# The order of TensorE's work in two attentions: planned by modelled clocks and a seeded search at build time

### Which function is being tuned?

```python
scores = jnp.einsum('bhqd,bhkd->bhqk', q, k) / math.sqrt(Hd)      # first attention
attn = jax.nn.softmax(scores + causal[None, None], axis=-1)
out = jnp.einsum('bhqk,bhkd->bhqd', attn, v)
...
scores = jnp.einsum('bqhd,bkhd->bhqk', q, k) * scale               # second attention
scores = jnp.where(causal[None, None], scores + bias[None], jnp.finfo(scores.dtype).min)
attn = jax.nn.softmax(scores, axis=-1)
out = jnp.einsum('bhqk,bkhd->bqhd', attn, v).reshape(B, S, H)
...
x = x + _layernorm(_L0_attn_ref(_layernorm(x), ...))
x = x + _layernorm(_L0_ffn_ref(_layernorm(x), ...))                # 16 experts, top 4
x = x + _layernorm(_L1_attn_ref(_layernorm(x), ...))
x = x + _layernorm(_L1_ffn_ref(_layernorm(x), ...))
```

### What was edited?

`plan` no longer interleaves by due times. `Clocks` models the times of TensorE, ScalarE and VectorE, of the slots and of the buffers, step by step. `merge` picks, at each step, among the next transpose, maxima, scores and values, by when each could start and by how long VectorE or ScalarE would have to wait for it. `plan` then moves single steps of that order by up to six places, 5000 times from a fixed seed, keeps a move if the modelled end is earlier (and, at first, some that are later), and returns the best order found with its slots. The steps themselves, their instructions and their waits are as they were.

```diff
 OFFSET = 16.0
 SLOTS = 3
-ROWS_AFTER = 3.6
-VALUES_TOGETHER = 2
 PROBS = 4
+STREAM, DRAIN, BACK, TURN, MASK_TURN, NEVER = 2.3e3, 0.21, 0.06, 0.11, 0.1, float("inf")
+EARLY_MAXIMA, EARLY_SCORES, SCORES_WEIGHT, VALUES_AT = (1.2, 0.58), (1.2, 0.31), (0.62, 1.1), (0.54, -0.07)
+VALUES_MOST, START_WEIGHT = 3, 4.5
+TRIES_OF_ORDER = 5000
 HALF = 4
...
+class Clocks:
+    def __init__(self, layer):
+        self.layer, self.tasks = layer, tasks_of(layer)
+        self.pe = self.act = self.dve = 0.0
+        self.free, self.users = [0.0] * SLOTS, [None] * SLOTS
+        self.low, self.rows, self.ready, self.used, self.sums, self.left = {}, {}, {}, {}, {}, {}
+        self.blocks, self.from_values = [], False
+        self.out, self.slot_of, self.before = [], {}, {}
+    def take(self, s):
+        slot = min(range(SLOTS), key=lambda each: self.free[each])
+        self.slot_of[s], self.before[s], self.users[slot] = slot, self.users[slot], s
+        return slot
+    def end(self):
+        return max(self.pe, self.act, self.dve)
+    def slot_free(self):
+        return max(self.pe, min(self.free) + BACK)
+    def pairs_cost(self, per, columns, masks):
+        turn = TURN if self.from_values else MASK_TURN if masks else 0.0
+        return per * (columns + masks) / STREAM + 0.03 + turn
+    def maximum(self, s):
+        masked, _, per, _, _, keys = maximum_units(self.layer, self.tasks[s[1]][1])[s[2]]
+        return self.pairs_cost(per, keys, masked * masked_keys(self.layer)), 2 * per * keys / 0.96e3 + 0.165
+    def score(self, s):
+        unit = score_units(self.layer, self.tasks[s[1]][1])[s[2]][s[3]]
+        _, q0, q1, diagonal = blocks_of(self.layer, self.tasks[s[1]][1])[unit[0]]
+        return self.pairs_cost(unit[2], q1 - q0, diagonal), 2 * unit[2] * (q1 - q0) * 0.84e-3 + 0.17
+    def score_start(self, s):
+        return max(self.slot_free(), self.rows[s[1]] if s[2:] == (0, 0) else 0.0)
+    def buffer_free(self, s):
+        if s[3] or len(self.blocks) < PROBS:
+            return 0.0
+        return self.used.get(self.blocks[-PROBS], NEVER)
+    def values_start(self, b):
+        before = self.left.get(b[0] - 2, 0.0 if b[0] < 2 else NEVER) if b[1] == 0 else 0.0
+        return max(self.pe, self.ready[b] + BACK, before + BACK)
+    def transpose_start(self, k):
+        return max(self.slot_free(), self.low[k] + BACK)
+    def step(self, s):
+        self.out.append(s)
+        k = s[1]
+        if s[0] == "M":
+            start, (cost, read) = self.slot_free(), self.maximum(s)
+            self.pe, self.from_values = start + cost, False
+            slot = self.take(s)
+            self.dve = max(self.dve, self.pe + DRAIN) + read
+            self.free[slot] = self.dve
+        elif s[0] == "F":
+            self.dve += 0.55
+            self.low[k] = self.dve
+        elif s[0] == "T":
+            self.pe, self.from_values = self.transpose_start(k) + 0.27, True
+            slot = self.take(s)
+            self.dve = max(self.dve, self.pe + DRAIN) + 0.2
+            self.free[slot] = self.dve
+            self.rows[k] = self.dve + 2.0
+        elif s[0] == "E":
+            start, (cost, read), buffer = self.score_start(s), self.score(s), self.buffer_free(s)
+            self.pe, self.from_values = start + cost, False
+            slot, b = self.take(s), s[1:3]
+            if s[3] == 0:
+                self.blocks.append(b)
+            self.act = max(self.act, self.pe + DRAIN, buffer) + read
+            self.free[slot] = self.ready[b] = self.act
+        elif s[0] == "V":
+            _, q0, q1, _ = blocks_of(self.layer, self.tasks[k][1])[s[2]]
+            start = self.values_start(s[1:])
+            self.pe = start + 4 * (q1 - q0) / STREAM + 0.015 + TURN * (not self.from_values)
+            self.from_values = True
+            self.used[s[1:]] = self.sums[k] = self.pe + 0.2
+        elif s[0] == "P":
+            slot = retired_by(self.layer, s[2])
+            if slot is not None and self.free[slot] != NEVER:
+                self.before[s], self.free[slot] = self.users[slot], NEVER
+            self.pe, self.from_values = self.pe + 1.8, True
+        else:
+            self.act = max(self.act, self.sums[k]) + 0.58
+            self.left[k] = self.act
+def projections_of(layer, k, n):
+    if k != len(tasks_of(layer)) - 1:
+        return []
+    if layer == 0:
+        return [("P", k, n - 2)] if n in (2, 3) else []
+    return {6: [("P", k, 1), ("P", k, 2)], 7: [("P", k, 3)]}.get(n, [])
+def merge(layer, order=None):
+    c = Clocks(layer)
+    tasks = c.tasks
+    maxima, scores, values, turns, outs = [], [], [], [], []
+    queues = {"M": maxima, "E": scores, "V": values, "T": turns}
+    for k, (g, qc) in enumerate(tasks):
+        maxima += [("M", k, i) for i in range(len(maximum_units(layer, qc)))] + [("F", k)]
+        scores += [("E", k, n, i) for n, units in enumerate(score_units(layer, qc)) for i in range(len(units))]
+    order = list(order) if order else None
+    while maxima or scores or values or turns or outs:
+        if maxima and maxima[0][0] == "F":
+            c.step(maxima.pop(0))
+            turns.append(("T", c.out[-1][1]))
+        while outs and (c.sums[outs[0][1]] <= c.act or not scores):
+            c.step(outs.pop(0))
+        offers = []
+        if turns:
+            start = c.transpose_start(turns[0][1])
+            offers.append((start, -2.0 if c.low[turns[0][1]] + BACK <= c.pe + 0.05 else 0.5, "T"))
+        if maxima:
+            start, (cost, _) = c.slot_free(), c.maximum(maxima[0])
+            offers.append((start, c.dve - (start + cost + DRAIN) - EARLY_MAXIMA[layer], "M"))
+        if scores and scores[0][1] in c.rows and c.buffer_free(scores[0]) < NEVER:
+            start, (cost, _) = c.score_start(scores[0]), c.score(scores[0])
+            waits = max(c.act, c.buffer_free(scores[0])) - (start + cost + DRAIN)
+            offers.append((start, (waits - EARLY_SCORES[layer]) * SCORES_WEIGHT[layer], "E"))
+        if values and c.values_start(values[0][1:]) < NEVER:
+            offers.append((c.values_start(values[0][1:]), VALUES_AT[layer] if len(values) <= VALUES_MOST else -1.5, "V"))
+        if not offers:
+            outs and c.step(outs.pop(0))
+            continue
+        _, _, taken = min(offers, key=lambda offer: START_WEIGHT * (offer[0] - c.pe) + offer[1])
+        if order:
+            taken = order.pop(0)
+            if taken not in [offer[2] for offer in offers]:
+                return None
+        s = queues[taken].pop(0)
+        c.step(s)
+        qc = tasks[s[1]][1]
+        if s[0] == "E" and s[3] == len(score_units(layer, qc)[s[2]]) - 1:
+            values.append(("V", *s[1:3]))
+            for p in projections_of(layer, *s[1:3]):
+                c.step(p)
+        if s[0] == "V" and s[2] == len(blocks_of(layer, qc)) - 1:
+            outs.append(("O", s[1]))
+            if layer == 1 and s[1] == len(tasks) - 1:
+                c.step(("P", s[1], 0))
+    return c
+@lru_cache(None)
 def plan(layer):
-    tasks = tasks_of(layer)
...
+    best = merge(layer)
+    order = [s[0] for s in best.out if s[0] in "MEVT"]
+    draw = np.random.RandomState(layer)
+    last, warm = best.end(), TRIES_OF_ORDER
+    current = last
+    for left in range(warm, 0, -1):
+        at, by = draw.randint(len(order)), draw.choice([-6, -4, -3, -2, -1, 1, 2, 3, 4, 6])
+        to = min(max(at + by, 0), len(order) - 1)
+        other = order[:at] + order[at + 1:]
+        other.insert(to, order[at])
+        if other == order:
             continue
...
+        c = merge(layer, other)
+        if c is None:
             continue
...
+        end = c.end()
+        if end < current or draw.rand() < np.exp((current - end) / (0.4 * left / warm + 0.01)):
+            order, current = other, end
+            if end < last:
+                best, last = c, end
+    return best.out, best.slot_of, best.before
```

More of the change, by code:

```diff
@@ L11 @@
 from contextlib import ExitStack
+from functools import lru_cache
 import numpy as np
@@ L147, in retired_by @@
     return ({0: 2, 1: 2} if layer == 0 else {1: 2, 2: 2, 0: 1}).get(i)
-def maximum_cost(layer, qc, i):
-    _, _, per, _, _, keys = maximum_units(layer, qc)[i]
-    return 2 * per * keys / 0.96e3 + 0.15
-def plan(layer):
-    tasks = tasks_of(layer)
[L159 to L188, removed]
@@ new lines, in plan @@
+@lru_cache(None)
+def plan(layer):
+    best = merge(layer)
[9 more added lines that the diff above has]
+        if other == order:
@@ L189, in plan @@
             continue
-        delayed.append(s)
-        if s[0] != "E":
+        c = merge(layer, other)
+        if c is None:
             continue
[L193 to L267, removed]
@@ L268, in plan @@
-    return out, slot_of, before
+        end = c.end()
[4 more added lines that the diff above has]
+    return best.out, best.slot_of, best.before
 def sandwich(nc, io, out):
```

### What does the profiler show before the change?

One profiled execution on the slowest core, in us unless ns is written; L12 is line 12 of the kernel. 1 busy time (PEld: TensorE's weight loads), 2 busy tenths in 40 slices (PEclk: granted clock), 3 DMA queues, 4 the chain that ended last, 5 costly groups with the idle time before them and its releaser, 6 DMA issues.

```text
span 432.7 us, 6595 instructions; the slowest of 8 cores (424.3 to 432.7 us)
## 1 busy us (share of the span) xinstructions
PE 348.8 (81%) x2661; PEld 200.5 (46%) x2661; DVE 252.4 (58%) x431; ACT 163.5 (38%) x218; POOL 78.3 (18%) x150
## 2 busy tenths in 40 slices
PE   0699859978687988887989999993976798879934
PEld 0355535544333342343767775582443444444623
DVE  1755696779777666315325733344359767872363
ACT  1153405653556556475111123200420446557022
POOL 4648140211010103223121200001000000000074
PEclk9999977999899898899999999997895699998968
DMA  7142000000000601000857410000020000000001
GB/s 185 49 112 80 1 4 2 16 17 14 2 17 3 183 3 50 18 14 16 269 89 245 126 36 2 0 2 0 0 50 0 2 3 2 3 3 2 2 1 48
DMA packets 14908, 18.07 MB, mean 42 GB/s; under 512 B 4269, under 2 KB 10221, under 8 KB 14878
## 3 DMA queue, kind: packets, MB, share of 16 engines
q1 hardware_dynamic: 13214, 15.48, 12.8%
q0 software_dynamic: 1664, 2.17, 2.1%
HBM read 15.22 MB, written 0.66 MB: 37 GB/s over the span
## 4 chain that ended last, share of the span: by engine, by line
PE 59%; DVE 25%; DMA 4%; issue 4%; ACT 4%; POOL 3%; SPq 1%; POOLq 0%; DVEq 0%
DVE tops L1066 19%; PE psum L1022 12%; PE psum L1425 7%; PE psum L825 7%; PE psum L965 5%; PE psum L1009 5%; PE psum L842 4%; PE psum L988 4%; PE psum L1443 4%; PE psum L870 3%; ACT prob L1043 3%; PE psum L1228 2%; DMA x<-in_x 2%; POOL rstd L446 1%; PE psum L811 1%
## 5 line engine op out<-in xcount | busy, mean ns | idle before, releaser
L1066 DVE TENSOR_REDUCE tops<-psum 128x2 f32<-128x1024 f32 (+3 forms) x120 | 132.7, 1148 | 42.0 <-PE psum L988 41.7
L1043 ACT ACTIVATE prob<-psum 128x1024 f32<-128x1024 f32 (+3 forms) x128 | 111.4, 895 | 114.9 <-PE psum L1009 113.6
L1009 PE MATMUL psum<-qT,kT 64*128 64x512 f32 (+7 forms) x320 | 59.3, 405 | 8.2 <-DVE tops L1066 5.4
L988 PE MATMUL psum<-kT,qT 64*128 64x512 f32 (+3 forms) x288 | 61.0, 451 | 5.3 <-DVE tops L1066 3.6
L1022 PE MATMUL psum<-prob,val 128*32 128x512 f32 (+7 forms) x640 | 60.8, 502 | 0.0
L965 PE MATMUL psum<-earlier_queries,eyes 64*128 64x128 bf16 (+2 forms) x384 | 28.4, 227 | 15.9 <-DVE tops L1066 9.9
L445 POOL TENSOR_SCALAR shifted<-moments 128x1 f32<-128x1 f32 (+2 forms) x23 | 5.5, 241 | 191.3 <-DVE moments L432 190.7
L988 PEld LDWEIGHTS psum<-kT,qT 64*128 64x128 f32 x288 | 29.2, 209 | 21.1 <-issue 8.9
L1009 PEld LDWEIGHTS psum<-qT,kT 64*128 64x128 f32 x320 | 29.3, 196 | 15.6 <-DVE tops L1066 8.7
L1100 POOL DMA_DIRECT2D norm<-heads x32 | 15.9, 502 | 110.0 <-ACT heads L1052 110.0
L965 PE MATMUL psum<-later_keys,eyes 64*128 64x256 bf16 (+2 forms) x288 | 29.7, 288 | 7.1 <-DVE tops L1066 3.6
(11 more groups left out here) (115 smaller groups left out, 415.1 us busy)
## 6 DMA issues: line engine op xcount, KB each, us to landing
prob<-in_w_in SPq DMA_DIRECT2D x14, 256.0 KB, 3.4
prob<-in_w_down SPq DMA_DIRECT2D x14, 128.0 KB, 4.0
w_qkv<-in_w_qkv SPq DMA_DIRECT2D x2, 768.0 KB, 8.2
w_qkv<-in_w_in SPq DMA_DIRECT2D x6, 256.0 KB, 4.5
x<-in_x SPq DMA_DIRECT2D x2, 512.0 KB, 7.4
norm<-heads POOLq DMA_DIRECT2D x32, 32.0 KB, 1.8
scratch<-in_w_down SPq DMA_DIRECT2D x8, 128.0 KB, 5.2
normT<-inverses POOLq DMA_DIRECT2D x4, 256.0 KB, 5.0
```

Of the source, the lines that this page charges most:

```text
L988: last = nc.tensor.matmul(psum[:, slot_bank(s) + half, (a - a0) * keys:(a - a0 + 1) * keys], qT[halves[half], g, qc, a, j * P:(j + 1) * P] ...
L1009: last = nc.tensor.matmul(psum[:, slot_bank(s) + half, (a - a0) * (q1 - q0):(a - a0 + 1) * (q1 - q0)], kT[halves[half], g, a, kb * P:(kb + ...
L1043: nc.scalar.activation(prob[:, v % PROBS, a0:a0 + per, :, 0:q1 - q0].rearrange("p a h q -> p h a q"), psum[:, slot_bank(s):slot_bank(s) + ...
L1066: nc.vector.reduce_max(tops[:, k, 0 if masked else 1, :, a0:a0 + per, j], psum[:, slot_bank(s):slot_bank(s) + 2, 0:per * keys] .rearrange( ...
```

### How long did it take before?

| what | us |
|---|---|
| median of 3 runs | 431.91 |
| lowest and highest of them | 431.0, 449.75 |
| the profiled execution, its own time | 434.51 |
| span of its slowest core (core 3) | 432.7 |
| spans of all cores | 424.3 to 432.7 |
| busy in the span: TensorE | 348.8 (81%) |
| VectorE | 252.4 (58%) |
| ScalarE | 163.5 (38%) |

### Did it help?

The kernel now needs 3.3% less time.

The changed kernel takes 417.56 us (median of 4 runs, 415.88 to 420.06) against 431.91 us before on the same chip (median of 3 runs, 431.0 to 432.85). The ratio is 0.967, with a 95% interval from 0.960 to 0.975: faster by 3.3%, 14.4 us.

What follows compares the result with a forecast made beforehand. TensorE's idle time, 30.8 us in four stages of both attentions, was taken to bound the gain; about 40% of it, 8 to 9 us in the first and 3 in the second, 12 in all, gave 420 us, range 410 to 430.

Steps and rivals of the forecast that it cites:

- The mechanism: Both attentions: no engine is full, the loss is in the order; placing units by starving reader and splitting value pairs recovers it.
- the sum: Whole kernel: 8 to 9 us from the first attention and 3 from the second, 12 in all, giving 420 us.
- The loss is in the order, and VectorE runs dry behind two values in one piece: First attention: two value blocks take 1.85 us in one piece between VectorE's turns; its waits for maxima come to 28.4 us.
- Each unit is placed by which reader would starve: Both attentions: the change places units by which of VectorE or ScalarE would starve, removing no arithmetic; no separate size given.
- TensorE's idle time bounds the gain (30.8 us in four stages of the two attentions), and about 40% of it goes: TensorE's idle time: 13.0, 5.8 and 4.4 us in the first attention, 7.6 in the second; about 40% goes.
- 8 to 9 us in the first attention, 3 in the second, 12 in all: Both attentions: the predicted gain, taken as about 40% of TensorE's 30.8 us of idle time.
- The first term: First attention: a predicted gain of 8 to 9 us.
- The gain reaches the end: After the attentions: what follows waits on the last heads, so the 12 us should reach the kernel's end.
- More changes between values and the rest would cost 0.05 us at each of 250 units and could give back 12 us: TensorE's fixed order: stalls would give 432 us or, with more waits, 436; within 2% 0.32, slower by over 2% 0.08.
- The other half of that rival: TensorE's fixed order: waits the model places wrongly stall it; a few more would give 436 us; no separate chance given.
- The search on a model whose costs fit the rows: Order of both attentions: the search uses fitted costs, 0.905 us for a 512-column value, half of 1.85; no separate gain given.

### Why was the prediction right?

The forecast was 420 us, within 410 to 430, and the time is 417.56. The mechanism held. That the figure came so close is in part luck: the gain of the two attentions was put too low by about 5 us, and some 3 us of what the choice brings were lost again by the search, for which the sum had no term.

**The main cause.** Before, TensorE waited for a PSUM slot that VectorE held, then worked on values, which need no slot, while VectorE ran dry. The change puts single values into those waits. TensorE's waits for VectorE's reductions in the first attention fell from 16.8 to 4.1 us, VectorE's waits for maxima from 28.4 to 12.2 us, and that attention from 145.1 to 132.6 us. With the values alone moved into slot waits, and maxima, scores and transposes in their old order, the kernel took 422.2, 422.5 and 427.5 us against 434.47 (ratio 0.976, interval 0.968 to 0.983), and the first attention 136.5 us: 8.6 of the 12.5 us, about two thirds. The rest goes with choosing among transposes, maxima and scores as they can start. The run that keeps their old order still waits 8.4 us for the finish, transpose and transfer of the maxima, the changed kernel 3.3; that this difference makes up the missing 3.9 us was not tried by itself. The clock is a rival for this rest: with the values alone moved, all eight cores were granted 0.92 between 52 and 180 us, the cores of the changed kernel 0.92 to 0.95, and its one core at 0.92 took 136.1 us for the first attention, where those at 0.95 took 132.2 to 132.9. Whether the longer waits bring the lower clock wasn't separated.

**The loss is in the order, and VectorE runs dry behind two values in one piece.** Right that the order is the loss, but the pair is only its visible part. With single values in the old places the kernel took 430.14 us against 434.0, 0.8% less, and VectorE still waited 26.5 us. With the new choice and values held back in pairs it took 437.39. Single values and their places pay only together: 414.9 us with both, without the search.

**Each unit is placed by which reader would starve.** That is only a part of the choice, and alone it doesn't pay. The choice also weighs when TensorE could start each unit; with that weight at zero, so that the readers alone decide, and without the search the kernel took 475.5 and 477.7 us against 434.47, and TensorE stood 24.1 us of the first attention in front of transposes and their transfers.

**TensorE's idle time bounds the gain (30.8 us in four stages of the two attentions), and about 40% of it goes.** The bound was the useful step: 13.8 us of idle time remain in the four stages that answer to them, on the same core. So 17 us went, 55%, and the share was set too low.

**8 to 9 us in the first attention, 3 in the second, 12 in all.** Measured 12.5 and 4.3, from the medians of the eight cores. The first term is the one that was mis-sized. In the first attention's last four tasks the maxima are finished 18.7 us apart, not 21.5, and in its long middle stage (67 us before, 57.5 after) VectorE's busy share rose from 71% to 85%.

**The gain reaches the end.** Mostly: 16.8 us in the two attentions, 0.8 given back between them, 14.4 us in the time of the slowest core. In the profiled execution the slowest core had the lowest granted clock of the eight, 0.916; its first attention took 3.5 us more than the median, and the stretch from there to the second 3 us more. So part of the gain depends on the core.

**More changes between values and the rest would cost 0.05 us at each of 250 units and could give back 12 us.** The cost is real and the count too high. A block of values alone holds TensorE 0.99 us where two in one piece held it 1.85, so a split pair costs 0.13 us. The plan has 39 runs of values instead of 23 in the first attention and 26 instead of 16 in the second; 26 more at 0.13 us make an estimate of 3.4 us, which the filled waits outweigh. The other half of that rival, waits that the model places wrongly, did come true, in the search.

**What the forecast left out: the clock.** In the long middle stage TensorE was idle 13.0 of 67 us and granted a clock of 0.92 before, idle 3.8 of 57.5 us and granted 1.00 after. The Trainium skill (Perfetto Trace Analysis, Matmul Optimizations) says that matmuls should run back to back in batches, because the engine scales power with utilization; read as the clock, these two rows agree in direction. With the values alone moved into slot waits the clock was 0.92 over 52 to 180 us, before the change 0.93 (medians of the cores), and 8.6 us were won all the same; so the clock is not the cause of those.

**The search on a model whose costs fit the rows.** The forecast didn't separate the search from the choice that it starts from. Without the 5000 moves the kernel took 414.9 us (ratio 0.956, interval 0.951 to 0.960, against 0.967, 0.960 to 0.975, with them). On one chip the first attention took 130.0 us unsearched and 133.0 searched, the second 80.3 and 80.4 (the searched one in the changed kernel's own profile). The search made nothing better, and the first attention about 3 us longer. The costs fitted; a wait was missing. The model lets a piece of the output projection start without its slot: on the chip TensorE waits there 2.4 us for ScalarE in the searched order and 0.3 in the unsearched one, 2.1 of the 3 us. The clock adds to it on some cores, but is not the whole: cores granted 0.95 between 52 and 180 us took 131.9 to 132.9 us searched and 130.2 to 130.8 unsearched. A search with that wait in its model was not tried. In the second attention the model's own gain (run by itself, `plan` ends it at 77.9 us searched and 80.3 unsearched) wasn't gained either, and why stays open.

The Trainium skill (Perfetto Trace Analysis, Optimization Strategy) reads the same gap repeating on an engine as a possible sign that there isn't enough SBUF or PSUM for the next tile. Here many of the gaps did stand behind slots, but 17 of the 30.8 us of idle time went with the same three slots and four buffers, by order alone.

### What carries over to other kernels?

Where one engine feeds two readers through a few shared buffers, look at what it does right after it has waited for a buffer: work that needs no buffer belongs into that wait, one piece at a time. Choose the next step by when it can start first, and only then by the reader that would run dry; the second alone made this kernel 10% slower. A search on a model should be timed against the order it started from, and its gain is no better than the waits that the model knows.

### What was not expected of the hardware?

With each step chosen only by the reader that would run dry, TensorE stood 24.1 us in front of transposes and their transfers, and the clock granted to it fell too. On core 3 (start:end, length, busy time and instructions of TensorE, its weight loads, VectorE, ScalarE and GpSimd; third from the end the clock):

```profile
51.50:90.00 38.50, 24.53 (x258) 14.26 (x262) 23.39 (x33) 12.67 (x20) 6.28 (x9) 0.78 0.01 2
90.00:150.00 60.00, 46.25 (x418) 21.13 (x410) 40.70 (x49) 25.40 (x30) 8.02 (x16) 0.83 0.05 12
```

In the same stretches the changed kernel without its search was granted 0.82 and 1.00:

```profile
51.50:90.00 38.50, 31.23 (x348) 17.16 (x344) 32.33 (x46) 13.77 (x18) 9.38 (x15) 0.82 0.03 7
90.00:150.00 60.00, 53.99 (x558) 24.08 (x558) 52.85 (x62) 36.71 (x43) 6.82 (x15) 1.00 0.16 43
```

The traces record only two levels, 1 (2.4 GHz) and 0.5 (1.2 GHz), so a mean below 1 is a mixture of them. In the second stretch a bad order seems to cost twice: TensorE is idle longer, and its 46.3 us of busy time hold 418 matmuls at 0.83, where 54.0 us hold 558 at 1.00, 0.11 us a matmul against 0.10 (of a mixture of units that is not the same). The Trainium skill (TensorE: Matmul & The Clock Gate, A second HAM failure mode: psum-queue depth-cycling) tells of a kernel whose short idle times between groups of matmuls made the clock go up and down and cost throughput; these rows agree in direction, and how much of the 477.7 us of that execution is the clock was not separated.
